# First stage of a graph convolution in another order: 64x98 one-hots for the degrees, the variances' root ahead of the degrees' root, range tables ahead of the row scales

## The chip, the cores and the metric

The kernel runs on one core of one Trainium2 chip. Its engines are TensorE (PE, with its weight loads as PEld), VectorE (DVE), ScalarE (ACT), GpSimd (POOL) and SyncE (SP, which here only starts DMAs). The metric is the device time of one execution in microseconds, median of several runs; lower is better.

## The reference

One layer of a graph network with 6250 nodes, 106250 directed edges (sorted by target, self loops among them) and 512 features, and behind it a mixture-of-experts layer. Cut to what the change touches:

```python
def _gcn_conv(x, edge_index, W, b):            # x has gone through _layernorm
    xw = x @ W.T
    loop = jnp.arange(n); row = concat([edge_index[0], loop]); col = concat([edge_index[1], loop])
    deg = jax.ops.segment_sum(jnp.ones_like(row), col, num_segments=n)
    dinv = jnp.where(deg > 0, jax.lax.rsqrt(deg), 0.0)
    msgs = (dinv[row] * dinv[col])[:, None] * xw[row]
    return jax.ops.segment_sum(msgs, col, num_segments=n) + b
def _layernorm(x, eps=1e-05):
    return (x - mean(x)) / sqrt(var(x) + eps)
x = x + gelu(batch_norm(_gcn_conv(_layernorm(x)))) + _layernorm(x)
x = x + experts(_layernorm(x))                 # top 4 of 16 experts and 2 shared ones
```

The first stage needs per node: its degree plus one, the root of that (dinv), the root of the row's variance (rstd), and from both the scale ysc = rstd * dinv with which each row of x is written to a table ytab in device memory, as a high and a low float16 half. The second stage gathers rows of ytab by edge and sums them by target.

## The kernel before

Nodes are padded to 49 tiles of 128 (T = 49). Edges are laid out as 896 columns of 128 (CPAD): dst_i holds the target of each edge, one chunk of 128 edges per column. Each engine has its own program, written out by hand; semaphores order them, no scheduler does.

**Degrees.** A node's number is split in a low and a high part. For groups of 28 chunks (OH) VectorE compares dst_l and dst_h with iota_rep and writes two one-hot tensors in the arena: oh_l, 128 low values x 28 chunks (L652, 3584 elements), and oh_h, 49 high values x 28 chunks (L654, 1372 elements). TensorE (L1290) then takes chunk c of both, one column per 28 elements, and adds oh_l[c].T @ oh_h[c] in one PSUM tile, so that the result has the degree of node 128 t + p at [p, t]. There are 32 groups and two buffers (b=2): VectorE writes group n+2 when TensorE is done with group n (s_ohused), TensorE starts a group when VectorE has both one-hots (s_oh). L1285 starts the sum with ones (the self term), L1292 ends it.

**Row statistics.** Beside that ScalarE sums rows of x and, with nmean, their squares (L1109), 49 each.

**Roots.** VectorE copies the degrees out (L664, s_degs), GpSimd raises them to the power -0.5 (L518, dinv), then VectorE's veps = ssq/D + EPS (L667) in the same way (L520, rstd). VectorE waits for both and makes dinv_ys, ysc and ybi (L670 to L672, s_ysc), on which ScalarE waits.

**Range tables.** From dst_rows (dr_i) VectorE works out which chunks each tile of targets needs: a shift and two reductions (L675 to L677), nine operations on candidates (L680 to L688), two transposes on TensorE (L1296), ten small operations (L691 to L701), four small matmuls (L1299 to L1302), and eleven more (L704 to L714). They stand on VectorE behind ybi and ahead of the rows; tab is what the gathers' loops are bounded by.

**Rows.** In 7 groups of 7 rows ScalarE writes the high half (L1123) of every row and the fp32 row z for the first Z_ACT = 4 of a group (L1125). VectorE writes z for the other three (L720) and then all seven low halves z - high (L727). SyncE stores each finished row in ytab (L372). ScalarE may write row k of the next group when VectorE has its low half and its store has landed. When all 49 are stored, ytab is released and the gathers start (first ScalarE's load of yself, L1138).

## Time and profile before

| | us |
|---|---|
| runs: lowest, median, highest of 3 | 2843.64, 2844.28, 2854.05 |
| span of the profiled execution | 2856.8 |
| from there: first stage, to the first use of ytab | 189.5 |
| gather stage, to about | 1383 |

The profiled execution's own time is given by its span: 12.5 us over the median. Busy shares of the span are PE 75%, DVE 57%, POOL 51%, PEld 48%, ACT 31%; they are means over stages with different limits. The first stage is 6.6% of the span, so one looks at its timeline and not at the shares. A matmul's end is modelled in the trace, its start is not. "Idle before, releaser" is the time that an engine stood still ahead of an instruction, and what ended it.

### The profile page before, as it was taken

To read this page: it belongs to the slowest core of one execution; us is meant where nothing else is said; L and a number is where in the kernel's file an instruction comes from. 1 tells how busy PE (TensorE), PEld (TensorE's weight loads), DVE (VectorE), ACT (ScalarE), POOL (GpSimd) and SP (SyncE) were. 2 spreads that over 40 slices of the span, in tenths; PEclk is the share of its full clock that TensorE was granted. 3 is DMA by queue.
4 is the path that set the end of the run, shared out by engine and by line. 5 is a ranking of instruction groups with operands and counts; after the bars stand their busy time and mean duration, and the time that the engine had idled before them with its cause. 6 is when DMAs were issued, how large, how long until landed. Compare 5 with 4: busy or idle time off the path is not lost.

```text
span 2856.8 us, 56178 instructions
## 1 busy us (share of the span) xinstructions
PE 2147.6 (75%) x13415; PEld 1360.4 (48%) x13416; DVE 1641.4 (57%) x4004; ACT 888.4 (31%) x1823; POOL 1463.3 (51%) x1596
## 2 busy tenths in 40 slices
PE   7416766767777666767588708699999999988887
PEld 7402433433333333333466602376767767655554
DVE  8663444443334444443588799456566666657666
ACT  8360101111010000100377600254544545533333
POOL 1227777777777777777244400233333333256665
PEclk9998888889887778888655555799999999999999
DMA  6077888887778888887244420565565555578887
GB/s 214 25 250 249 253 268 265 261 259 235 223 221 267 282 285 281 277 288 244 89 162 160 171 95 0 198 197 187 194 199 193 187 195 195 180 234 264 267 255 240
DMA packets 238023, 607.62 MB, mean 213 GB/s; under 512 B 31664, under 2 KB 50992, under 8 KB 233264
## 3 DMA queue, kind: packets, MB, share of 16 engines
q0 software_dynamic: 104960, 344.02, 39.1%
q1 hardware_dynamic: 96608, 193.88, 19.5%
q10 hardware_dynamic: 36432, 69.48, 6.8%
q8 instruction: 8, 0.13, 0.0%
q14 instruction: 15, 0.12, 0.0%
HBM read 471.98 MB, written 135.27 MB: 213 GB/s over the span
## 4 chain that ended last, share of the span: by engine, by line
PE 43%; issue 15%; DVE 15%; DMA 12%; POOL 9%; DVEq 3%; ACT 2%; POOLq 1%; ACTq 0%; SPq 0%; PEldq 0%
PE bank L1451 10%; PE bank L1469 10%; DMA arena<-ytab,idx 8%; PE bank L1325 7%; PE bank L1341 5%; POOL arena L531 4%; PE bank L1438 4%; DMA arena<-btab,idx 3%; DVE arena L1072 2%; POOL arena L624 2%; POOL r L552 2%; PE bank L1290 2%; PE bank L1509 1%; DVE sel L749 1%; PE bank L1429 1%
## 5 line engine op out<-in xcount | busy, mean ns | idle before, releaser
L531 POOL DMA_INDIRECT arena<-ytab,idx x896 | 870.0, 971 | 367.8 <-issue 175.4
L1325 PE MATMUL bank<-arena,sel 128*128 x1792 | 543.1, 436 | 310.3 <-POOLq L535 265.9
L1325 PEld LDWEIGHTS bank<-arena,sel 128*128 x1792 | 186.1, 104 | 642.5 <-issue 573.8
L747 DVE COPY idx<-src_i x448 | 86.0, 192 | 669.9 <-PE bank L1325 606.1
L1451 PE MATMUL bank<-big 128*128 128x256 f16 (+1 forms) x3792 | 437.6, 273 | 13.6 <-issue 12.3
L1451 PEld LDWEIGHTS bank<-big 128*128 128x128 f16 x3792 | 370.0, 98 | 91.2 <-issue 21.0
L1469 PE MATMUL bank<-big 128*128 128x512 f16 x1296 | 297.4, 379 | 0.5 <-DVE big L1007 0.5
L1147 ACT ACTIVATE agg_ts<-bank 128x512 f32<-128x512 f32 x49 | 29.3, 597 | 825.2 <-PE bank L1334 825.2
L595 POOL DMA_INDIRECT big<-xntab,idx x220 | 211.1, 959 | 125.7 <-POOL idx L591 89.1
L591 POOL COPY idx<-wraw 128x2 int32 (+1 forms) x110 | 20.2, 183 | 489.6 <-DVE big L997 331.2
L624 POOL DMA_INDIRECT arena<-btab,idx x196 | 202.1, 1031 | 119.2 <-DVE arena L1072 64.4
L749 DVE TENSOR_SCALAR sel<-iota,tbase,dst_f 128x128 f16 x896 | 262.8, 339 | 0.1
L1341 PE MATMUL bank<-agg_ts,w_sb 128*128 128x128 f32 x1568 | 203.8, 292 | 33.7 <-ACT agg_ts L1147 33.7
L1231 ACT ACTIVATE big<-bank,b1c,wex_s 128x256 f32<-128x256 f32 x216 | 121.9, 564 | 327.8 <-PE bank L1451 327.7
L1341 PEld LDWEIGHTS bank<-agg_ts,w_sb 128*128 128x128 f32 x1568 | 194.5, 206 | 47.9 <-ACT agg_ts L1147 47.9
L1007 DVE SCALAR_TENSOR_TENSOR big<-big,wex_s 128x256 f16<-128x256 f32 x216 | 104.6, 484 | 180.5 <-ACT big L1236 180.5
L1017 DVE SCALAR_TENSOR_TENSOR big<-bank,wex_s,big 128x512 f32<-128x512 f32 x216 | 152.2, 746 | 86.5 <-PE bank L1469 86.5
L1509 PE MATMUL bank<-big,arena 128*128 128x512 f16 x588 | 146.6, 403 | 46.4 <-DVE arena L1053 46.4
L1469 PEld LDWEIGHTS bank<-big 128*128 128x128 f16 x1296 | 118.6, 98 | 131.8 <-DVE big L1007 27.9
L1072 DVE SCALAR_TENSOR_TENSOR arena<-arena,wraw 128x512 f32<-128x512 f32 x196 | 148.1, 756 | 42.6 <-DMA arena<-btab,idx 22.8
L1438 PE MATMUL bank<-ident,big 128*128 128x128 f16 x2136 | 142.8, 220 | 30.3 <-DVE big L997 24.0
L1219 ACT ACTIVATE big<-bank 128x512 f16<-128x512 f16 x218 | 116.2, 582 | 144.7 <-PE bank L1438 144.7
(248 smaller groups left out, 2796.2 us busy)
## 6 DMA issues: line engine op xcount, KB each, us to landing
btab<-big ACTq DMA_DIRECT2D x108, 512.0 KB, 4.6
wraw<-in_w SPq DMA_DIRECT2D x72, 512.0 KB, 6.9
wtab<-wspl SPq DMA_DIRECT2D x18, 1024.0 KB, 5.2
big<-wtab SPq DMA_DIRECT2D x18, 1024.0 KB, 5.0
arena<-ytab,idx POOLq DMA_INDIRECT x896, 3.8
big<-in_x SPq DMA_DIRECT2D x7, 1792.0 KB, 18.5
ytab<-arena SPq DMA_DIRECT2D x49, 256.0 KB, 2.0
yself<-ytab ACTq DMA_DIRECT2D x49, 256.0 KB
```

The lines of the kernel that those rows point to most:

```text
L531: pool.indirect_dma_start(rows[:, k, :], None, ytab, bass.IndirectOffsetOnAxis(ap=idx[:, k:k + 1], axis=0)).then_inc(s_gather[q], 16)
L595: pool.indirect_dma_start(xg[:, j, q, :], None, xntab, bass.IndirectOffsetOnAxis(ap=idx2[:, j, q:q + 1], axis=0)).then_inc(s_xg[j][q], 16)
L624: pool.indirect_dma_start(yk[:, j, k, :], None, btab, bass.IndirectOffsetOnAxis(ap=idx4[:, j, k:k + 1], axis=0)).then_inc(s_yk[j], 16)
L749: nc.vector.tensor_scalar(sel[:, bass.ds(slot + q, 1), :], iota16[:, :].unsqueeze(1), tbase[:, bass.ds(t, 1)], dst_f[:, bass.ds(c + q, 1)] ...
L1017: nc.vector.scalar_tensor_tensor(y_s[:, j, q, :].unsqueeze(1), bank[4 + q][:, :].unsqueeze(1), unscale_2, b2r[:, bass.ds(e, 1), :], ALU.mu ...
L1072: V.scalar_tensor_tensor(acc[:, q, :], yk[:, q, k, :], wk[:, bass.ds(t, 1), k:k + 1].rearrange("p a k -> p (a k)"), acc[:, q, :], ALU.mult ...
L1325: mm = nc.tensor.matmul(agg_b[par][:, :], w, rows_flat[:, bass.ds(slot * (2 * D) + (2 * q + part) * D, D)], start=False, stop=False)
L1341: mm = nc.tensor.matmul(ht_ps[:, m, :], w_sb[:, k, m * P:(m + 1) * P], agg_ts[:, k, :], start=(k == 0), stop=(k == KD - 1))
L1438: mm = nc.tensor.transpose(dst[u][:, m, :], src[:, u * D + m * P:u * D + (m + 1) * P], ident16[:, :])
L1451: mm = nc.tensor.matmul(o, w1_parts[:, u, k, m * P:(m + 1) * P], x_hl[:, 0:nq, v, k, :], start=(k == 0 and u == 0 and v == 0), stop=(k == ...
L1469: mm = nc.tensor.matmul(bank[4 + q][:, :], v[:, m, q * P:(q + 1) * P], W2[:, u, m, :], start=(m == 0 and u == 0 and v is hh), stop=(m == K ...
L1509: mm = nc.tensor.matmul(bank[4 + q][:, :], v[:, u, q * P:(q + 1) * P], W2[:, part, u % KH, :], start=(u == 0 and part == 0 and v is hhs), ...
```

## The change

The low part of a node's number is 64 values and the high part 98 (LO, HI). So the one-hots of a group have 1792 and 2744 elements, the matmul's stationary operand has 64 columns and its moving one 98. The counts then stand as 64x98; VectorE copies them to SBUF (deg_lo), and three fp32 matmuls put the even columns in partitions 0 to 63, the odd ones in 64 to 127 (by to_upper, a shifted identity that GpSimd makes) and add the self term. veps moves from VectorE to GpSimd, and GpSimd takes the variances' root before the degrees'. On VectorE dst_f's cast moves behind the one-hots, the shift and the two reductions of the tables stand ahead of the wait for the degrees, the other table operations ahead of the wait for the two roots. Z_ACT goes from 4 to 3: ScalarE writes three z per group, VectorE four.

```diff
+LO, HI = 64, 2 * T
-Z_ACT = 4
+Z_ACT = 3
...
-        oh_l = arena[:, 0:2 * P * OH].rearrange("p (b j c) -> p b j c", b=2, c=OH)
-        iota_rep = arena[:, 2 * P * OH:3 * P * OH].rearrange("p (j c) -> p j c", c=OH)
-        oh_h = arena[:, 3 * P * OH:3 * P * OH + 2 * T * OH].rearrange("p (b j c) -> p b j c", b=2, c=OH)
+        oh_l = arena[:, 0:2 * LO * OH].rearrange("p (b j c) -> p b j c", b=2, c=OH)
+        oh_h = arena[:, 2 * LO * OH:2 * (LO + HI) * OH].rearrange("p (b j c) -> p b j c", b=2, c=OH)
...
@@ GpSimd
+            pool.affine_select(out=to_upper, in_=ones[0:LO, :], pattern=[[-1, P]], compare_op=ALU.is_equal,
+                               fill=0.0, base=LO, channel_multiplier=1).then_inc(s_const, 1)
...
+            pool.wait_ge(s_ssq, T)
+            pool.tensor_scalar(veps[:, :], ssq[:, :], 1.0 / D, EPS, ALU.mult, ALU.add).then_inc(s_veps, 1)
+            pool.wait_ge(s_veps, 1)
+            pool.tensor_tensor(rstd[:, :], veps[:, :], mhalf[:, :], ALU.pow).then_inc(s_rstd, 1)
             pool.wait_ge(s_degs, 1)
             pool.tensor_tensor(dinv[:, :], deg[:, :], mhalf[:, :], ALU.pow).then_inc(s_dinv, 1)
-            pool.wait_ge(s_veps, 1)
-            pool.tensor_tensor(rstd[:, :], veps[:, :], mhalf[:, :], ALU.pow).then_inc(s_rstd, 1)
@@ VectorE
-            link(nc.vector.tensor_copy(dst_f[:, :], dst_i[:, :]))
...
-            dve.wait_ge(s_deg, 1)
-            nc.vector.tensor_copy(deg[:, :], deg_ps[:, 0:T]).then_inc(s_degs, 1)
-
-            dve.wait_ge(s_ssq, T)
-            nc.vector.tensor_scalar(veps[:, :], ssq[:, :], 1.0 / D, EPS, ALU.mult, ALU.add).then_inc(s_veps, 1)
-            dve.wait_ge(s_dinv, 1)
-            dve.wait_ge(s_rstd, 1)
-            link(nc.vector.tensor_scalar(dinv_ys[:, :], dinv[:, :], 1.0 / YS, None, ALU.mult))
-            link(nc.vector.scalar_tensor_tensor(ysc[:, :], rstd[:, :], YS, dinv[:, :], ALU.mult, ALU.mult))
-            nc.vector.tensor_tensor(ybi[:, :], nmean[:, :], ysc[:, :], ALU.mult).then_inc(s_ysc, 1)
-            dve.wait_ge(s_ysc, 1)
-
             link(nc.vector.tensor_scalar(dr_i[:, :, :], dr_i[:, :, :], 7, None, ALU.logical_shift_right))
             link(nc.vector.tensor_reduce(mn[:, :], dr_i[:, :, :], AX.X, ALU.min))
             link(nc.vector.tensor_reduce(mx[:, :], dr_i[:, :, :], AX.X, ALU.max))
+            dve.wait_ge(s_deg, 1)
+            nc.vector.tensor_copy(deg_lo, deg_ps[0:LO, 0:HI]).then_inc(s_deglo, 1)
+            link(nc.vector.tensor_copy(dst_f[:, :], dst_i[:, :]))
+            dve.wait_ge(s_degp, 1)
+            nc.vector.tensor_copy(deg[:, :], deg_ps[:, HI:HI + T]).then_inc(s_degs, 1)
...
             nc.vector.tensor_tensor(rcol[:, 3:4], rcol[:, 2:3], rcol[:, 4:5], ALU.add).then_inc(s_rcol, 1)
+            dve.wait_ge(s_dinv, 1)
+            dve.wait_ge(s_rstd, 1)
+            link(nc.vector.tensor_scalar(dinv_ys[:, :], dinv[:, :], 1.0 / YS, None, ALU.mult))
+            link(nc.vector.scalar_tensor_tensor(ysc[:, :], rstd[:, :], YS, dinv[:, :], ALU.mult, ALU.mult))
+            nc.vector.tensor_tensor(ybi[:, :], nmean[:, :], ysc[:, :], ALU.mult).then_inc(s_ysc, 1)
+            dve.wait_ge(s_ysc, 1)
@@ TensorE
-                        mm = nc.tensor.matmul(deg_ps[:, 0:T], oh_l[:, k, :, c], oh_h[:, k, :, c], start=False, stop=False)
+                        mm = nc.tensor.matmul(deg_ps[0:LO, 0:HI], oh_l[:, k, :, c], oh_h[:, k, :, c], start=False, stop=False)
...
+            pe.wait_ge(s_deglo, 1)
+            by_half = deg_lo.rearrange("p (t a) -> p a t", a=2)
+            nc.tensor.matmul(deg_ps[:, HI:HI + T], ident[0:LO, :], by_half[:, 0, :], start=True, stop=False)
+            nc.tensor.matmul(deg_ps[:, HI:HI + T], to_upper, by_half[:, 1, :], start=False, stop=False)
+            nc.tensor.matmul(deg_ps[:, HI:HI + T], ones[0:1, 0:P], ones[0:1, 0:T], start=False, stop=True).then_inc(s_degp, 1)
```

VectorE's program behind the one-hots' loop, before (deg is the degrees' copy, wspl holds dr_i and the candidates):

```order
L664 COPY deg<-bank 128x49
L667 TENSOR_SCALAR veps<-ssq 128x49
L670 TENSOR_SCALAR dinv_ys<-dinv 128x49
L671 SCALAR_TENSOR_TENSOR ysc<-rstd,dinv 128x49
L672 TENSOR_TENSOR ybi<-nmean,ysc 128x49
L675 TENSOR_SCALAR wspl<-wspl 128x896
L676 TENSOR_REDUCE mn<-wspl 128x7
L677 TENSOR_REDUCE mx<-wspl 128x7
L680 TENSOR_TENSOR wspl<-iota_t,mn 128x343
```

and now:

```order
L672 TENSOR_SCALAR wspl<-wspl 128x896
L673 TENSOR_REDUCE mn<-wspl 128x7
L674 TENSOR_REDUCE mx<-wspl 128x7
L676 COPY arena<-bank 64x98
L677 CAST dst_f<-dst_i 128x896
L679 COPY deg<-bank 128x49
L682 TENSOR_TENSOR wspl<-iota_t,mn 128x343
L683 TENSOR_TENSOR wspl<-mx,iota_t 128x343
L684 TENSOR_TENSOR wspl<-wspl 128x343
L685 TENSOR_SCALAR mn<-chunk_id 128x7
```

The degrees' copy has become two with a cast between them, the shift and the reductions stand ahead of it, and the scales have gone from here; they follow at the end of the table operations, which before ran on into the operations on one row. VectorE around rcol, before:

```order
L699 TENSOR_SCALAR rcol_i<-rcol_i 49x1
L700 CAST rcol<-rcol_i 49x1
L701 TENSOR_TENSOR rcol<-rcol 49x1
L704 COPY rrow<-bank 1x147
L705 COPY tot<-bank 1x1
```

and now, with the scales between rcol and rrow:

```order
L702 CAST rcol<-rcol_i 49x1
L703 TENSOR_TENSOR rcol<-rcol 49x1
L706 TENSOR_SCALAR dinv_ys<-dinv 128x49
L707 SCALAR_TENSOR_TENSOR ysc<-rstd,dinv 128x49
L708 TENSOR_TENSOR ybi<-nmean,ysc 128x49
L712 COPY rrow<-bank 1x147
L713 COPY tot<-bank 1x1
```

Behind the last rcol operation VectorE now waits for both roots. GpSimd's program from its last constants to the gathers, before:

```order
L512 AFFINE_SELECT upper<-ones 128x128
L515 CAST ident<-ident 128x128
L518 TENSOR_TENSOR dinv<-deg,mhalf 128x49
L520 TENSOR_TENSOR rstd<-veps,mhalf 128x49
L523 TENSOR_LOAD toti
```

and now:

```order
L518 AFFINE_SELECT upper<-ones 128x128
L520 AFFINE_SELECT arena<-ones 64x128
L523 CAST ident<-ident 128x128
L526 TENSOR_SCALAR veps<-ssq 128x49
L528 TENSOR_TENSOR rstd<-veps,mhalf 128x49
L530 TENSOR_TENSOR dinv<-deg,mhalf 128x49
L533 TENSOR_LOAD toti
```

One select and veps are added, and the variances' root stands ahead of the degrees'.

## Rows read from the trace of the kernel before

**Rows 1.** Busy time by stretch: PE, PEld, DVE, ACT, POOL, each with count; then clock, DMA.

```profile
135.10:189.50 54.40, 0.00 (x0) 0.00 (x0) 42.38 (x70) 46.63 (x66) 0.00 (x0) 1.00 0.63 236
189.50:1383.00 1193.50, 826.18 (x3706) 430.13 (x3706) 489.10 (x1663) 117.41 (x295) 870.03 (x896) 0.85 0.80 255
```

**Rows 2.** Groups of instructions to 104.3 us: total busy us, mean ns; idle before.

```profile
L1290 PE MATMUL bank<-arena 128*128 128x49 f16 x896 | 87.7, 272 | 6.7 <-DVE arena L654 6.7
L1290 PEld LDWEIGHTS bank<-arena 128*128 128x128 f16 x896 | 81.8, 146 | 12.6 <-DVE arena L654 12.0
L652 DVE TENSOR_TENSOR arena<-arena,wspl 128x3584 f16<-128x3584 f16 x32 | 64.7, 2023 | 4.0 <-PE bank L1290 3.9
L654 DVE TENSOR_TENSOR arena<-arena,wspl 128x1372 f16<-128x1372 f16 x32 | 27.8, 867 | 0.0
```

**Rows 3.** Timeline of the first groups of one-hots: start us, length us, engine, line.

```profile
9.05 2.03 DVE L652 TENSOR_TENSOR arena<-arena,wspl 128x3584 f16<-128x3584 f16 x1
11.92 5.49 PE L1290 MATMUL bank<-arena 128*128 128x49 f16 x56 [2.04 <-DVE arena L654]
14.83 2.02 DVE L652 TENSOR_TENSOR arena<-arena,wspl 128x3584 f16<-128x3584 f16 x1 [0.24 <-PE bank L1290]
17.69 2.56 PEld L1290 LDWEIGHTS bank<-arena 128*128 128x128 f16 x28 [0.50 <-DVE arena L654]
```

**Rows 4.** Single lines (ns min/median/max), and timeline stretches, of later matmuls.

```profile
L1438 PEld LDWEIGHTS bank<-ident,big x2136: 97/98/151, 1819.6 to 2832.4; 128*128 128x128 f16 x195
L1438 PE MATMUL bank<-ident,big x2136: 219/219/314, 1819.6 to 2832.5; 128*128 128x128 f16 x195
...
2208.28 1.06 PE L1438 MATMUL bank<-ident,big 128*128 128x128 f16 x16
...
L1389 PE MATMUL bank<-gate,arena x392: 366/374/397, 1407.9 to 1640.3; 128*128 128x16 f32 x196
...
1500.39 1.78 PEld L1389 LDWEIGHTS bank<-gate,arena 128*128 128x128 f32 x8 [0.49 <-ACT arena L1185]
```

**Rows 5.** Timeline at the end of the degrees.

```profile
104.47 0.21 DVE L664 COPY deg<-bank 128x49 f32<-128x49 f32 x1 [2.98 <-PE bank L1292]
104.77 8.23 POOL L518 TENSOR_TENSOR dinv<-deg,mhalf 128x49 f32<-128x49 f32 x1 [95.60 <-DVE deg L664]
121.27 0.19 DVE L670 TENSOR_SCALAR dinv_ys<-dinv 128x49 f32<-128x49 f32 x1 [16.49 <-POOL rstd L520]
```

**Rows 6.** Timeline of ScalarE, the last square.

```profile
88.46 0.18 ACT L1109 ACTIVATION_READ_ACCUMULATOR wraw<-big,nmean  x1
```

**Rows 7.** Single lines, and timeline, of VectorE beside GpSimd in the normalization.

```profile
L552 POOL TENSOR_TENSOR r<-ve,mhalf x49: 583/967/1079, 1399.3 to 1632.5; 128x1 f32<-128x1 f32 x49
...
L848 DVE SCALAR_TENSOR_TENSOR nb<-mv,r x49: 1211/1219/1225, 1399.9 to 1633.4; 128x1 f32<-128x1 f32 x49
...
1457.99 1.26 POOL L557 TENSOR_TENSOR sel<-arena 128x512 f32<-128x512 f32 x1
1458.06 1.22 DVE L848 SCALAR_TENSOR_TENSOR nb<-mv,r 128x1 f32<-128x1 f32 x1 [0.44 <-POOL r L552]
```

**Rows 8.** Timeline of the range tables on VectorE.

```profile
121.98 0.63 DVE L675 TENSOR_SCALAR wspl<-wspl 128x896 int32<-128x896 int32 x1
...
124.88 0.52 DVE L680 TENSOR_TENSOR wspl<-iota_t,mn 128x343 f32<-128x343 f32 x1
...
131.76 0.15 DVE L701 TENSOR_TENSOR rcol<-rcol 49x1 f32<-49x1 f32 x1
...
132.68 0.30 DVE L704 COPY rrow<-bank 1x147 f32<-1x147 f32 x1 [0.77 <-PE bank L1302]
```

**Rows 9.** Timeline of the rows' start.

```profile
135.13 1.46 DVE L720 TENSOR_SCALAR arena<-big,ysc,ybi 128x512 f32<-128x512 f32 x3
136.51 4.29 DVE L727 TENSOR_TENSOR arena<-arena 128x512 f16<-128x512 f32 x7
...
139.69 0.81 ACT L1123 ACTIVATE arena<-big,ybi,ysc 128x512 f16 x1 [9.85 <-DVE arena L727]
```

More of the change, by code:

```diff
@@ L323, in gnn_ffn @@
         s_deg = sem("s_deg")
+        s_deglo = sem("s_deglo")
+        s_degp = sem("s_degp")
         s_degs = sem("s_degs")
@@ L491, in link @@
                 pool.wait_ge(s_pool, n[0])
-            pool.iota(iota_rep[:, :, :], [[1, P], [0, OH]], base=0, channel_multiplier=0,
+            pool.iota(iota_rep[:, :, :], [[1, HI], [0, OH]], base=0, channel_multiplier=0,
                       allow_small_or_imprecise_dtypes=True).then_inc(s_const, 1)
@@ L651, in onehots @@
                 c = bass.ds(i * 2 * OH + k * OH, OH)
-                nc.vector.tensor_tensor(oh_l[:, k, :, :], iota_rep[:, :, :],
-                                        dst_l[:, c].unsqueeze(1).to_broadcast([P, P, OH]), ALU.is_equal).then_inc(s_oh, 1)
-                nc.vector.tensor_tensor(oh_h[:, k, :, :], iota_rep[:, 0:T, :],
-                                        dst_h[:, c].unsqueeze(1).to_broadcast([P, T, OH]), ALU.is_equal).then_inc(s_oh, 1)
+                nc.vector.tensor_tensor(oh_l[:, k, :, :], iota_rep[:, 0:LO, :],
+                                        dst_l[:, c].unsqueeze(1).to_broadcast([P, LO, OH]), ALU.is_equal).then_inc(s_oh, 1)
+                nc.vector.tensor_tensor(oh_h[:, k, :, :], iota_rep[:, :, :],
+                                        dst_h[:, c].unsqueeze(1).to_broadcast([P, HI, OH]), ALU.is_equal).then_inc(s_oh, 1)
             for k in range(2):
@@ L1283, in _ @@
         def _(pe):
-            pe.wait_ge(s_const, 13)
-            nc.tensor.matmul(deg_ps[:, 0:T], ones[0:1, 0:P], ones[0:1, 0:T], start=True, stop=False)
+            pe.wait_ge(s_const, 14)
+            nc.tensor.matmul(deg_ps[0:LO, 0:HI], zero16[:, 0:LO], zero16[:, 0:HI], start=True, stop=False)
             with pe.Fori(0, NB // 2) as i:
@@ L1289, in _ @@
                     for c in range(OH):
-                        mm = nc.tensor.matmul(deg_ps[:, 0:T], oh_l[:, k, :, c], oh_h[:, k, :, c], start=False, stop=False)
+                        mm = nc.tensor.matmul(deg_ps[0:LO, 0:HI], oh_l[:, k, :, c], oh_h[:, k, :, c], start=False, stop=False)
                     mm.then_inc(s_ohused, 1)
-            nc.tensor.matmul(deg_ps[:, 0:T], zero16[:, 0:P], zero16[:, 0:T], start=False, stop=True).then_inc(s_deg, 1)
+            nc.tensor.matmul(deg_ps[0:LO, 0:HI], zero16[:, 0:LO], zero16[:, 0:HI], start=False, stop=True).then_inc(s_deg, 1)
+            pe.wait_ge(s_deglo, 1)
[3 more added lines that the diff above has]
+            nc.tensor.matmul(deg_ps[:, HI:HI + T], ones[0:1, 0:P], ones[0:1, 0:T], start=False, stop=True).then_inc(s_degp, 1)
             pe.wait_ge(s_rng, 1)
```

10 lines of the change are left out of this document (7 added, 3 removed).

## The prediction

> **What bounds the kernel now.** I read the busy time by stretches first [rows 1]: behind 189.5 us come the gathers, where GpSimd issues 870 us of indirect DMAs in 1193 us. Then I followed the timeline up to there; it is one chain with hardly any overlap between its parts. Everything behind 189.5 us starts on the finished ytab, so what the first stage saves is taken off the end one for one.
>
> In the first stage four things follow each other. (1) Degrees, 9.05 to 104.5: VectorE writes one-hots, TensorE contracts them, 32 groups of 28 chunks. VectorE is busy 92.5 us of it, TensorE 87.7 [rows 2], and both wait a little in every pair of groups [rows 3]: 2.91 us pass from a group's first matmul (11.92) to the one-hots that reuse its buffer (14.83), and 2.86 from there to the next matmuls on it (17.69). That ring, not either engine, sets some 5.79 us per pair. (2) Two roots on GpSimd, 8.2 us each, for which VectorE waits 16.49 us [rows 5]. (3) Range tables on VectorE [rows 8] while ScalarE, from 121.98 on, runs 11 passes and then stops for 9.85 us, since VectorE comes to the first rows only at 135.13 [rows 9]. (4) Six more groups of seven rows, ScalarE at 11 passes per group: 66 passes in 46.63 us busy [rows 1], 0.706 each. The squares end at 88.64 [rows 6], so the variances' root could run 24 us earlier than it does.
>
> **One-hots.** VectorE's 3584 elements take 2.023 us, 1372 take 0.867 [rows 2]: a slope of 0.523 ns and 0.15 us fixed. So 1792 take 1.09 and 2744 take 1.58 us. Starts lie 0.08 us closer than durations: a group falls from 2.74 to 2.52 us, a pair on VectorE alone to 5.03. TensorE's spacing is the open price. Today 28 loads of 128 columns take 2.56 us, each 0.146, so pairs of load and matmul follow at 89 ns [rows 2, 3]. Contiguous operands run at 56 ns for 128 moving columns, load hidden [rows 4]; here both operands step by 56 bytes. Low end: 98 contiguous columns, 43 ns. If loads set the 89 ns (0.70 ns a column) and moving columns cost the same, 98 of them are 68 ns. If load and matmul share a path, 162 columns against 177 give 81 ns. If the 49 moving columns set it, 98 cost 178 ns. The load itself is 48 ns longer than a contiguous one [rows 2, 4], so the step is paid on loads for certain; I take 75 ns, between 68 and 81, and keep 43 and 178. The ring then is 27 x 0.075 + 0.52 on TensorE and 2.66 on VectorE: 5.20 us per pair, not 5.79.
>
> The first one-hot starts 0.7 us earlier, as dst_f's cast leaves (the shift L675 on the same 896 elements takes 0.63 and some 0.03 to the next [rows 8]). GpSimd's extra select is covered by its shorter iota and by the 2.6 us until the first group is ready. Alone, the one-hots would end at 8.3 + 15 x 5.20 + 5.1 (the last pair waits for nothing) = 91.4. Before they end at 104.47 less 2.98, 101.5 [rows 5].
>
> **The root beside the one-hots.** At 88.64 GpSimd starts veps (0.2 to 0.5 us, between a small GpSimd copy and its 512-wide operation; I take 0.3) and then 8.2 us of root. The trace says what GpSimd and VectorE do to each other: a 128x1 VectorE operation with two SBUF inputs, L848, takes 1.219 us in all 49 executions, because L557 runs on GpSimd, and both end within 0.03 us; a one-element root on GpSimd takes 0.58 us alone and 0.97 where L852 runs [rows 7]. So the later starter waits for the whole of the earlier one. The one-hot operation has two SBUF inputs and the root reads SBUF: I let the root stop VectorE for 8.2 us, with veps and turnarounds 8.6. The one-hots end at 100.0.
>
> The Trainium skill says so more sharply: "SBUF — State Buffer", section "Who interferes with whom", lets a VectorE instruction with two SBUF inputs contend with a GpSimd instruction that reads SBUF, and whichever starts first blocks the other for its whole length. By that rule both overlaps that this change wants (root beside one-hots, tables beside root) are not had. Rows 7 agree for a streaming operation; no row shows a long root doing it.
>
> **Degrees to root.** The shift and two reductions now stand ahead of the wait: 2.9 us (121.98 to 124.88 [rows 8]), beside TensorE's last group (2.5); 0.3 is uncovered. Then VectorE copies the 64x98 counts (0.2), TensorE does three fp32 matmuls (0.7, as four small ones and their hand-over take 131.91 to 132.68 [rows 8]) with dst_f's 0.7 us cast beside them, VectorE copies again (0.2): 1.2 us more than the one copy of before. The degrees' root is asked for at 104.2, about where it stands today (104.77 [rows 5]), but it is now the only one behind it.
>
> **Tables beside the root.** One table operation (0.52) gets in first, then the root holds the port from 104.7 to 112.9. The tables' remaining 6.5 us (7.03 from L680 to L701 [rows 8], less the one) follow it, and only behind them VectorE waits for the roots and makes ysc and ybi, 0.75. ScalarE's rows start at 120.2, not 121.98: 1.8 us saved. Without the tables' place in front it would have been 113.7, so VectorE's program order now costs what the overlap was to bring.
>
> **Rows.** From ybi VectorE needs 2.5 us to the first z (132.68 to 135.13 [rows 8, 9]); before it needed 13.15, from 121.98. With four z of 0.46 us (three take 135.13 to 136.51) and then 3.18 us from the first low half to ScalarE's next pass (136.51 to 139.69: low half, store, landing [rows 9]), ScalarE's second group starts 7.5 us behind its first, not 17.7: 10.2 saved. Each of the six groups that follow has 10 passes of 0.706 us (7.06), not 11 (7.76): 4.2 saved. VectorE's group grows to 4 x 0.46 + 7 x 0.61 (seven in 4.29) + 0.3 = 6.4 us, still below 7.06; the first low half starts some 3.1 us into a group and is stored 3.18 later, 0.8 before its buffer is wanted. The tail behind the last pass (186.3 to 189.5) stays.
>
> **Sum.** 1.8 + 10.2 + 4.2 = 16.2 us against the profiled execution's span of 2856.8. That span lies 12.5 above the median of the runs, 2844.28; an absolute saving carries over: 2828.1. Within this case: at 68 ns VectorE sets the pair (5.03), the one-hots end at 89, the shift may slip in ahead of the root and the reductions, which have one input, run beside it: 22 us saved. At 81 ns it is 14, and at an unchanged 89 ns 10.5. So 2822 to 2834.
>
> **Rivals.** *The root does not hold the port* (0.17). For: rows 7 show streaming operations, and a root is mostly arithmetic, 8.2 us for 49 elements. Then its end, 88.64 + 0.5 + 8.2 = 97.4, is later than the degrees (95.2 + 1.3) and sets the second root: 105.6, tables hidden, rows from 106.4. Saved 15.6 + 14.4 = 30 us: 2814.
>
> *Moving columns set the spacing* (0.10), the slower side: L1290 on TensorE. At 178 ns a group is 28 x 0.178 + 0.25 = 5.2 us and TensorE alone needs 167 us; the block hides partly (3 us left), rows start at 199, 77 later, less 14.4: 63 slower, 2907. For: each matmul lasts 272 ns [rows 2], where a contiguous one would take about 184 (219 for 128 columns, less 79 columns at 0.44 [rows 4]). Against: in a stream that waits for weights, L1389, the matmul's time includes that wait (374 ns for 16 columns), so 272 proves nothing. The kernel gets slower from about 105 ns of spacing.
>
> *Narrow weights load slowly* (0.06). The dearest load in the trace is fp32's, 8 in 1.78 us, so 207 ns for 128 columns [rows 4]; 64 of them would be 104 ns. TensorE then needs 6.3 us a pair, and the saving is gone: 2843. The Trainium skill has the reason: "TensorE: Matmul & The Clock Gate", section "Weight-path perf modes — Fast Weight Load (FWL) and DoubleRow", grants the fast load only to weights of 128 columns that are not fp32. Whether the loads here use it no row tells.
>
> **Numbers.** Forecast 0.60, the three rivals 0.17, 0.10 and 0.06; 0.07 is left for what I don't see. About 0.5% (14 us) is what a measurement of this kernel can tell from no change. The forecast's own range straddles it: two thirds lie beyond. Faster: 0.40 + 0.17 + 0.02 = 0.59; same: 0.20 + 0.06 + 0.03 = 0.29; slower: 0.12. The range takes in the forecast, the free root and the slow weights, with 3 us below 2814 for the row stage: 2811 to 2845; it leaves out the wide moving operand.
>
> **What would show it.** In the changed profile: groups of 28 at 75 ns, pairs at 5.20 us; one VectorE one-hot (or the shift) of some 9 to 10 us near 90 us, ending with the first long root; one table operation of over 8 us beside the second; rows from 120; ScalarE's stop shrunk from 9.85 to about 0.5 us; 10 passes per group at 7.05 us; gathers from 173.3. VectorE operations of normal length beside the roots would prove the first rival, matmuls of over 350 ns the second, loads of over 100 ns spacing the third. A pair at 5.6 us would mean that the spacing did not move. If ScalarE stopped inside the row groups, the stores would be what I missed.

## The result, and the profile after

| | before | after |
|---|---|---|
| median of the runs, us | 2847.07 (2843.64 to 2854.05, 4) | 2896.61 (2895.68 to 2896.79, 4) |
| span of the profiled execution, us | 2856.8 | 2894.8 |
| first use of ytab (yself load), us | 189.51 | 230.12 |

The ratio is 1.0169 (95% interval 1.0152 to 1.0185): the changed kernel is slower by some 50 us, where the forecast was 2828 and the range ended at 2845. The first stage accounts for 40.6 us (230.12 less 189.51). The interval puts the whole at 43 to 53 us; what goes beyond 40.6 is not in the two profiles. Behind the yself load 2667.3 us pass before and 2664.7 after, and in the fourteen profiled executions whose yself load I read (these two and twelve of the kernels below) this part lies between 2653 and 2672 without order. So marks in the first stage tell more than a single time, and I read both.

Where do the 40.6 us come from? First the groups of instructions to 165 us, the answer to [rows 2] (total busy us, mean ns; idle before):

```profile
L1298 PE MATMUL bank<-arena 128*64 128x98 f16 x896 | 154.0, 349 | 3.5 <-DVE arena L663 3.5
L1298 PEld LDWEIGHTS bank<-arena 128*64 128x64 f16 x896 | 153.6, 197 | 3.7 <-DVE arena L663 3.7
L663 DVE TENSOR_TENSOR arena<-arena,wspl 128x2744 f16<-128x2744 f16 x32 | 50.6, 1582 | 0.0
L661 DVE TENSOR_TENSOR arena<-arena,wspl 128x1792 f16<-128x1792 f16 x32 | 35.0, 1093 | 67.0 <-PE bank L1298 66.9
```

VectorE's operations have the lengths that were worked out (1.09 and 1.58 us) but wait 67 us for TensorE, against 4.0 [rows 2]. TensorE is busy without a gap; the chain of waits has the whole loop as one piece:

```profile
11.14 153.97 PE bank L1298 x896
```

153.97 us for 896 matmuls is 171.8 ns each, against 89 before (from the loads; 93 from the matmuls, as e3 below shows) and 75 in the forecast. The roots come next (timeline; GpSimd and VectorE; answers to [rows 5, 8]):

```profile
89.41 1.61 DVE L663 TENSOR_TENSOR arena<-arena,wspl 128x2744 f16<-128x2744 f16 x1
89.67 9.43 POOL L528 TENSOR_TENSOR rstd<-veps,mhalf 128x49 f32<-128x49 f32 x1
93.22 1.09 DVE L661 TENSOR_TENSOR arena<-arena,wspl 128x1792 f16<-128x1792 f16 x1 [2.20 <-PE bank L1298]
94.22 1.58 DVE L663 TENSOR_TENSOR arena<-arena,wspl 128x2744 f16<-128x2744 f16 x1
...
165.42 0.25 DVE L676 COPY arena<-bank 64x98 f32<-64x98 f32 x1 [4.41 <-PE bank L1300]
...
167.51 0.21 DVE L679 COPY deg<-bank 128x49 f32<-128x49 f32 x1 [1.30 <-PE bank L1305]
...
167.80 8.39 POOL L530 TENSOR_TENSOR dinv<-deg,mhalf 128x49 f32<-128x49 f32 x1 [68.69 <-DVE deg L679]
168.18 0.52 DVE L683 TENSOR_TENSOR wspl<-mx,iota_t 128x343 f32<-128x343 f32 x1
...
176.22 0.19 DVE L706 TENSOR_SCALAR dinv_ys<-dinv 128x49 f32<-128x49 f32 x1 [1.57 <-POOL dinv L530]
```

Neither root stops VectorE: one-hots of 1.09 and 1.58 to 1.61 us lie beside the first, and beside the second all table operations have their length of before (0.52); VectorE has 1.57 us left to wait. The rows, the answer to [rows 9]:

```profile
176.94 0.82 ACT L1131 ACTIVATE arena<-big,ybi,ysc 128x512 f16<-128x512 f32 x1 [88.06 <-DVE ybi L708]
...
179.38 1.92 DVE L728 TENSOR_SCALAR arena<-big,ysc,ybi 128x512 f32<-128x512 f32 x4
...
184.39 0.82 ACT L1131 ACTIVATE arena<-big,ybi,ysc 128x512 f16 x1 [0.27 <-DVE arena L735]
```

ScalarE's stop has shrunk from 9.85 [rows 9] to 0.27 us; its second group starts 7.45 us behind the first.

In marks: counts on VectorE 60.95 us later (165.42 against 104.47); the hand-over to deg adds 2.09; from deg to ScalarE's rows 9.43 us instead of 17.51, 8.08 saved; from there to the yself load 53.18 instead of 67.53, 14.35 saved. 60.95 + 2.09 - 8.08 - 14.35 = 40.6.

**The clock in the loop.** The profile's clock column shows 1.00 through the whole loop of both kernels. That is no measurement: the column has 1.00 wherever the trace holds no clock record, and the first record is a rise to full speed at 204.2 us before and at 246.4 after. How long a matmul lasts tells the level. e13, a kernel of the experiments below, has records from 17.25 us on. Groups of its loop at 11 to 14 us (no record yet), 62 to 64 (granted clock 0.50) and 26 to 40 (1.00):

```profile
L1298 PE MATMUL bank<-arena 128*128 128x98 f16 x34 | 3.1, 280 | 5.9 <-DVE arena L662 5.8
L1298 PE MATMUL bank<-arena 128*128 128x98 f16 x27 | 2.4, 280 | 1.0 <-DVE arena L662 1.0
L1298 PE MATMUL bank<-arena 128*128 128x98 f16 x166 | 8.8, 209 | 6.1 <-DVE arena L662 6.1
```

Ahead of its first record TensorE ran at the lower level (1.2 GHz, where 2.4 is full speed). For the changed kernel the last of the three fp32 matmuls behind the loop says the same; timeline of it, of the same one in e13 (granted clock 0.50), and in e6 (1.00 by a record that begins at 16.86 us):

```profile
166.75 0.65 PE L1305 MATMUL bank<-ones 1*128 1x49 f32 x2
94.40 0.65 PE L1305 MATMUL bank<-ones 1*128 1x49 f32 x2
100.27 0.42 PE L1306 MATMUL bank<-ones 1*128 1x49 f32 x2
```

So the loops of both kernels ran at the lower level, and the clock is not what parts them. The same holds for the loops of e3, e4 and e8, whose first records are rises at 246.9, 199.6 and 229.5 us.

### The profile page after: what moved, and what is told of

The parts are those of the page before. It is cut to its first block, busy times and chain, and to the rows that moved or that the text cites. A ratio compares the mean times of both kernels' runs of the same rounds, so it can differ in the third digit from the quotient of the medians.

```text
span 2894.8 us, 56199 instructions
## 1 busy us (share of the span) xinstructions
PE 2215.5 (77%) x13420; PEld 1439.3 (50%) x13421; DVE 1638.4 (57%) x4011; ACT 886.3 (31%) x1816; POOL 1465.7 (51%) x1598
## 4 chain that ended last, share of the span: by engine, by line
PE 44%; issue 14%; DVE 14%; DMA 13%; POOL 9%; DVEq 4%; ACT 2%; POOLq 1%; ACTq 0%; SPq 0%; PEldq 0%
PE bank L1464 10%; PE bank L1482 10%; DMA arena<-ytab,idx 9%; PE bank L1338 6%; PE bank L1298 5%; PE bank L1354 5%; POOL arena L541 4%; PE bank L1451 3%; DMA arena<-btab,idx 2%; DVE arena L1080 2%; POOL arena L634 2%; POOL r L562 2%; PE bank L1522 1%; DVE sel L757 1%; DVE st L847 1%
## 5 line engine op out<-in xcount | busy, mean ns | idle before, releaser
L1338 PE MATMUL bank<-arena,sel 128*128 x1792 | 533.2, 429 | 312.3 <-POOLq L545 264.4
L1354 PE MATMUL bank<-agg_ts,w_sb 128*128 128x128 f32 x1568 | 210.5, 298 | 33.7 <-ACT agg_ts L1155 33.7
L1354 PEld LDWEIGHTS bank<-agg_ts,w_sb 128*128 128x128 f32 x1568 | 201.2, 212 | 48.6 <-ACT agg_ts L1155 48.6
L1451 PE MATMUL bank<-ident,big 128*128 128x128 f16 x2136 | 142.8, 220 | 28.3 <-DVE big L1005 22.9
```

Of the source, the lines that this page charges most:

```text
L1338: mm = nc.tensor.matmul(agg_b[par][:, :], w, rows_flat[:, bass.ds(slot * (2 * D) + (2 * q + part) * D, D)], start=False, stop=False)
L1354: mm = nc.tensor.matmul(ht_ps[:, m, :], w_sb[:, k, m * P:(m + 1) * P], agg_ts[:, k, :], start=(k == 0), stop=(k == KD - 1))
L1451: mm = nc.tensor.transpose(dst[u][:, m, :], src[:, u * D + m * P:u * D + (m + 1) * P], ident16[:, :])
```

## The experiments

The theory after this result, M: **moving columns** set the spacing at 1.75 ns each where they step by 56 bytes, and roots leave VectorE alone. Its rivals: W, narrow **weights** (64 columns, not 128) load slowly; O, the new **order** does something to the loop.

**Each half alone.** e1 is the changed kernel with the matmuls of before, e2 the kernel before with the matmuls of the change.

```diff
# e1: changed kernel; the three fp32 matmuls and deg_lo go too
-nc.tensor.matmul(deg_ps[0:LO, 0:HI], oh_l[:, k, :, c], oh_h[:, k, :, c], ...)   # 64x98
+nc.tensor.matmul(deg_ps[:, 0:T], oh_l[:, k, :, c], oh_h[:, k, :, c], ...)       # 128x49
```

> The changed kernel's order, tables and row stage (ScalarE with 3 rows of 7), but the degree matmuls again 128x49. Theory M (the 98 strided moving columns set the spacing of the changed matmuls, and no root holds VectorE): spacing back at 89 ns, degrees copied at about 103.8 us, and from there to the issue of the self-loop row DMA 62.6 us as in the changed kernel, so at about 166.4 us against 189.51 before: 23.1 us saved, 2824 us, ratio 0.992. My predicted theory (the root of the variances holds VectorE for 8.2 us, tables not hidden beside the degrees' root, another 6.5 us): about 15 us less saved, 2839 us. If the reordering itself lengthened the degree loop (theory O): spacing stays near 172 ns and the time near 2896 us.

Measured: 2823.32 us, ratio 0.9896 (0.9873 to 0.9920). The loop is back at 87.6 us busy, and the yself load is issued at 166.61, 22.9 us earlier than before (23.1 expected). The kernel before had a median of 2852.8 in this comparison. The order alone is a gain, and the root beside one-hots of VectorE again shows nothing but normal lengths: 8.24 us for the root from 89.44, then 0.86 and 2.01 to 2.11 for the one-hots.

> The kernel before with the degree matmuls 64x98 alone, its order and its 4 rows of 7 on ScalarE kept. Theory M or W: spacing near 172 ns, degree stage 61 to 63 us longer, plus 1.2 us for the rearrangement: 2847 + 62.5 = 2909 to 2911 us, ratio 1.022. Theory O (the new order slows the matmuls, not their form): spacing near 75 ns and about 2836 us.

Measured: 2920.27 us, ratio 1.0236 (1.0219 to 1.0253), yself load at 253.04, 63.5 us later than before. The time is some 9 us above the expected 2909 to 2911, and the kernel before, at 2852.8 in this comparison, has 5.7 of them. Its matmuls again have a mean of 349 ns and 154.0 us busy. O falls. The order saves 22.9 us with either form (253.04 less 230.12, 189.51 less 166.61): the halves add up.

**What the columns cost.** In e3 and e4 each of four source lines does a quarter of the 896 matmuls in a form of its own, 14 in a row:

```diff
-for c in range(OH): matmul(deg_ps[:, 0:T], oh_l[:, k, :, c], oh_h[:, k, :, c])
+for c in range(OH // 2): matmul(deg_ps[0:w, 0:m], columns(k, w, w_step, c), columns(k, m, m_step, c))
```

> The kernel before with its degree matmuls in four forms, a quarter of them each on a line of its own: stationary x moving columns 128x49, 64x49, 128x98 and 64x98, all read with the step of 28 elements (56 bytes). The counts are not the degrees, so the output is not the reference's and the later stages see other values; the spacings are what counts. Theory M (moving columns set it): 89, 89, 172, 172 ns. Theory W (64 columns of weights load slowly): 89, 172, 89, 172 ns. Additive (weights columns cost as well): 89, about 75, 172, about 158 ns. Price of a moving column by M: (172 - 89) / 49 = 1.7 ns.

Timeline of e3, TensorE; L1294 is 128x49, L1296 64x49, L1300 128x98, L1302 64x98:

```profile
62.53 1.48 PE L1294 MATMUL bank<-arena 128*128 128x49 f16 x14
63.94 1.95 PE L1296 MATMUL bank<-arena 128*64 128x49 f16 x14
65.82 2.63 PE L1300 MATMUL bank<-arena 128*128 128x98 f16 x14
68.38 2.66 PE L1302 MATMUL bank<-arena 128*64 128x98 f16 x14
```

A block's length less one matmul's (mean 273, 305, 353, 354 ns), over 13, is the spacing: 93, 127, 175 and 177 ns. None of the three lists of expectations holds. M is right about 98 columns, whose spacing is the same with either width of weights. But the second line shows W as well: with 49 moving columns, 64 columns of weights are 34 ns *slower* than 128. Two prices then, and the larger one shows.

> The kernel before with its degree matmuls in four forms, all 128x49, a quarter each on its own line: moving contiguous with stationary at step 28; moving at step 28 with stationary contiguous; stationary at step 28 with moving at step 4 (8 bytes) and at step 8 (16 bytes). Output is not the reference's. Theory M: the spacing follows the moving operand's step: about 40 to 75 ns with it contiguous (the load of 128 strided weights is then next), 89 ns with only the weights contiguous, and with step 4 or 8 between. Theory W (the strided weights set it): 89 with contiguous moving, about 43 with contiguous weights, 89 at step 4 and 8.

Timeline of e4; all 128x49; L1294 has its moving columns contiguous, L1296 its weights, L1300 and L1302 have moving steps of 8 and 16 bytes:

```profile
60.87 1.10 PE L1294 MATMUL bank<-arena 128*128 128x49 f16 x14 [0.30 <-DVE arena L654]
61.79 1.37 PE L1296 MATMUL bank<-arena 128*128 128x49 f16 x14
63.59 1.09 PE L1300 MATMUL bank<-arena 128*128 128x49 f16 x14 [0.43 <-DVE arena L654]
64.50 1.49 PE L1302 MATMUL bank<-arena 128*128 128x49 f16 x14
```

Means of one are 242, 263, 242 and 275 ns; spacings 66, 85, 65 and 93 ns. With cheap moving columns the load of 128 weights at 56 bytes is next, at 65. With contiguous weights 49 moving columns cost 85, or 1.74 each. A step of 16 bytes is as dear as one of 56, one of 8 bytes is not.

> The kernel before with its degree matmuls in four forms, a quarter each on a line of its own (stationary columns at step x moving columns at step, in elements): 64 at 4 x 98 at 4; 98 at 28 x 64 at 28; 64 at 28 x 98 at 4; 128 at 4 x 49 at 4. Output is not the reference's. Theory M with a separate price W of narrow strided weights: first form 50 to 127 ns (it tells whether narrow weights are slow at a short step as well), second 64 x 1.75 = 112 ns if moving sets it or 127 ns if the fast load is lost below 128 columns, third 127 ns (weights as in e3's second form), fourth at most 65 ns. Theory M alone: 50, 112, 50, 50.

Timeline of e8; the second and third blocks wait for nothing:

```profile
62.83 1.45 PE L1294 MATMUL bank<-arena 128*64 128x98 f16 x14 [0.33 <-DVE arena L654]
64.21 2.86 PE L1296 MATMUL bank<-arena 128*98 128x64 f16 x14
67.00 1.96 PE L1300 MATMUL bank<-arena 128*64 128x98 f16 x14
68.90 0.85 PE L1302 MATMUL bank<-arena 128*128 128x49 f16 x14
```

Less means of 271, 370, 320 and 229 ns: 91, 192, 126 and 48 ns. Together with e3 this settles the size of W: a load of 64 columns at 56 bytes costs 126 or 127 ns under 98 moving columns at 8 bytes as under 49 at 56, one of 98 columns 192, so 1.95 ns a column, while 128 columns cost 65 in all (all at the lower clock level). The form with 98 columns as weights and 64 moving would have been even worse than the change.

**Layout.** If the step is what costs, a layout in sub-blocks of 4 chunks (step of 8 bytes) should give the split its gain. e6 does that to the changed kernel, e7 to e1:

```diff
-oh_l = arena[...].rearrange("p (b j c) -> p b j c", b=2, c=OH)
+oh_l = arena[...].rearrange("p (b g j c) -> p b g j c", b=2, g=OH // SG, c=SG)     # SG = 4
-matmul(..., oh_l[:, k, :, c], oh_h[:, k, :, c], ...)
+matmul(..., oh_l[:, k, c // SG, :, c % SG], oh_h[:, k, c // SG, :, c % SG], ...)
```

> The changed kernel with its one-hots laid out in sub-blocks of 4 chunks, so that TensorE reads both operands with a step of 4 elements (8 bytes), not 28 (56 bytes). Theory M (the 1.75 ns per moving column are the price of a step of 16 bytes and more): TensorE's spacing falls below 95 ns, VectorE's one-hots set the pair at 5.03 us, and the time is order only less 16 x 0.76 plus 1.2 = 2812 us. Theory M and W (64 columns of weights cost 127 ns whatever the step): pair about 7.6 us, about 2853 us. If VectorE pays for inner runs of 4 elements, its one-hots show it and the gain is smaller.

Measured: 2825.58 us, ratio 0.9912 (0.9887 to 0.9936), yself load at 163.26, 3.4 us earlier than e1. 56 matmuls take 5.24 us, so 90 ns; VectorE still waits 0.43 us in every pair, which takes 5.52 us, not 5.03. The expected 2812 us and 11 us against e1 were missed, since 90 ns still hold VectorE up. VectorE doesn't pay for the short runs (a pair of one-hots of 2.67 us). The clock is not what brought 172 down to 90: the first 56 matmuls of e6, ahead of its rise at 16.86 us, take 5.24 us as well, and e8's first form has 91 at the lower level.

> Order only (128x49 matmuls) with the same sub-blocks of 4. TensorE's spacing 65 ns or less (e4's third form had 65 with weights at step 28). If VectorE's prices stay (2.02 and 0.87 us), VectorE alone sets the pair, 5.5 us instead of 5.79: about 4.6 us less than order only, 2819 us. If it pays for the short runs, e.g. a quarter more, pair 7.0 us and 2842 us.

Measured: 2824.78 us, ratio 0.9896 (0.9876 to 0.9915), and the yself load at 166.74, the time of e1. The one-hots did what was expected: VectorE runs without a gap, and the degrees are copied at 98.61 instead of 104.02. But the gain is gone behind it. GpSimd's timeline:

```profile
88.18 8.27 POOL L519 TENSOR_SCALAR veps<-ssq 128x49 f32<-128x49 f32 x1 [83.53 <-ACT wraw L1108]
96.53 8.23 POOL L521 TENSOR_TENSOR rstd<-veps,mhalf 128x49 f32<-128x49 f32 x1
104.75 8.18 POOL L523 TENSOR_TENSOR dinv<-deg,mhalf 128x49 f32<-128x49 f32 x1
```

veps, 0.24 to 1.1 us in most of these kernels, takes 8.27 us: it ends at 96.45, 0.10 us behind the shift (95.73 to 96.34), VectorE's first operation after the row of one-hots. So the two engines do exclude each other, only the other way round than I had forecast, and the roots follow late and in a row (2819 us were expected). Two runs test that.

**VectorE and GpSimd.** e12 is e7 with the shift and the two reductions, which have one input, ahead of the last pair of one-hots instead of behind it.

```diff
-with dve.Fori(1, NB // 2) as i: ...one-hots
+with dve.Fori(1, NB // 2 - 1) as i: ...one-hots
 link(nc.vector.tensor_scalar(dr_i...)); link(nc.vector.tensor_reduce(mn...)); link(nc.vector.tensor_reduce(mx...))
+for k in range(2): ...one-hots of the last pair
```

> The 128x49 kernel with sub-blocks, whose GpSimd operation veps took 8.27 us while VectorE ran one-hots without a gap. Here the three table operations with one input (shift and two reductions, 2.8 us) stand ahead of the last pair of one-hots instead of behind it, near 90.3 us. Theory L (VectorE's two-input operations in an unbroken row keep GpSimd out, and a root once started needs nothing of them): veps ends in the shift at about 90.5, the root runs beside the last one-hots at 8.2 to 9.4 us, both of normal length; degrees copied at about 98.9, their root 99.3 to 107.7, rows from 108.5 instead of 113.7: 5 us less, 2819 us. If the long veps had another cause, rows stay at 113.7.

```profile
88.30 2.29 POOL L519 TENSOR_SCALAR veps<-ssq 128x49 f32<-128x49 f32 x1 [83.65 <-ACT wraw L1111]
90.67 8.23 POOL L521 TENSOR_TENSOR rstd<-veps,mhalf 128x49 f32<-128x49 f32 x1
...
92.77 5.53 DVE L655 TENSOR_TENSOR arena<-arena,wspl 128x3584 f16<-128x3584 f16 x4
```

veps ends at 90.59, again 0.10 us behind the shift (89.88 to 90.49); the root then runs beside four unbroken one-hots (92.77 to 98.30) that have their normal length. Rows start at 109.64 instead of 113.68, the yself load is at 162.69, 4.05 us earlier; 2822.64 us, ratio 0.9902 (0.9872 to 0.9932). The degrees came at 100.10, 1.2 later than expected, which is the difference to 5 us.

e9 puts a streaming addition of 128x1024 behind e1's first root; its result is used by nobody.

> The order-only kernel (128x49), with one streaming addition of 128x1024 fp32 behind the variances' root on GpSimd, beside the one-hots or the tables (its result is not used). Theory L (a streaming operation holds the port for its length, a root does not): the addition takes about 2.5 us (1.26 for 512 elements), and one two-input operation of VectorE or the addition itself shows a stretch longer by up to 2.5 us, the root 8.2 to 9.4 and the one-hots beside it normal. If nothing holds the port in this stage, both have their lengths.

```profile
97.46 0.87 DVE L658 TENSOR_TENSOR arena<-arena,wspl 128x1372 f16<-128x1372 f16 x1
98.24 2.02 DVE L656 TENSOR_TENSOR arena<-arena,wspl 128x3584 f16<-128x3584 f16 x1
...
99.84 2.65 POOL L523 TENSOR_TENSOR sel<-big 128x1024 f32<-128x1024 f32 x1
100.18 3.03 DVE L658 TENSOR_TENSOR arena<-arena,wspl 128x1372 f16<-128x1372 f16 x1
```

The one-hot that meets the addition takes 3.03 us, not 0.87, and both end within 0.7 us; the six that start beside the 9.88 us root of the same run take 0.96 (the first), 0.86 to 0.87 and 2.01 to 2.03. A streaming operation holds VectorE, a root of 49 elements does not. What it does wait for shows in its own length. In the changed kernel a one-hot is under way when the root starts at 89.67 and ends 1.34 us later (89.41 + 1.61); the root takes 9.43, 1.20 more than the 8.23 of e12. In e9 the one-hot under way ends 1.78 us after the root's start, and the root takes 1.65 more. In e1 the root starts 0.07 us ahead of a one-hot, takes 8.24, and the one-hot 2.11 instead of 2.02. By these lengths a root and a one-hot meet only at the root's start. 2831.5 us in one run, yself load at 168.89, 2.3 us behind e1.

**How many rows on ScalarE.** e5 is e1 with Z_ACT = 4 again.

> The reordered kernel with 128x49 matmuls (the run order only), with 4 instead of 3 rows of 7 on ScalarE. If 11 passes of 0.706 us per group are what bounds the row stage, as forecast, its seven groups become 0.7 us longer each: 4.9 us more than order only, 2828 us. If VectorE bounds it already, no difference (2823 us).

Measured: 2832.16 us, ratio 0.9922 (0.9898 to 0.9945), yself load at 171.09, 4.5 us behind e1. The passes on ScalarE bound the row stage, as forecast (4.9 us expected).

**Which operand, and what comes next.** e10 is e6 with 128 columns in each load: low and high one-hots of a sub-block stand side by side, and the load runs on into the high ones.

```diff
-matmul(deg_ps[0:LO, 0:HI], oh_l[:, k, c // SG, :, c % SG], oh_h[:, k, c // SG, :, c % SG], ...)
+matmul(deg_ps[:, 0:HI], oh[:, k, c // SG, 0:P, c % SG], oh[:, k, c // SG, LO:LO + HI, c % SG], ...)
```

> The kernel with sub-blocks and 64x98 counts, but each load reads 128 columns of weights: the 64 of the low one-hots and, behind them in the same sub-block, the first 64 of the high ones (their product lands in rows of the bank that nobody reads). If the price of narrow weights (91 ns for 64 columns at step 4) comes from their not being 128 columns, the spacing falls to 49 to 60 ns and VectorE sets the pair: its four operations took 5.10 us where the pair took 5.52, so the one-hots end 16 x 0.42 = 6.7 us earlier, near 90.5. If it comes from the step or the chunk layout, spacing stays at 91 ns or rises with the columns. Since VectorE then has no gap, its operations should hold GpSimd's small veps off until they end (as in the 128x49 kernel with sub-blocks, 8.27 us for veps), and the two roots follow each other: rows from about 90.5 + 0.5 + 2 x 8.3 = 107.7 against 110.2, so 2 to 3 us less than with narrow weights, 2823 us. If the free root holds: rows from 106.

Measured: 2829.75 us, ratio 0.9912 (0.9889 to 0.9936), yself load at 163.60, as e6; 2823 us were expected. Mean load 117 ns instead of 138, but 50 matmuls in 4.77 us, still 92 ns: at 8 bytes the 98 moving columns set the spacing (0.93 ns each). The expected fall to 49 to 60 ns was wrong; 49 columns at 8 bytes in e8 cost 48, which fits. veps, which was expected to be held off, took 0.28 us.

e11 is e10 with one root, of (variance + eps) x degree, ahead of the rows, and both single roots beside them.

```diff
+pool.tensor_tensor(dinv[:, :], veps[:, :], deg[:, :], ALU.mult)
+pool.tensor_tensor(ysc[:, :], dinv[:, :], mhalf[:, :], ALU.pow)        # the rows wait for this alone
```

> The kernel with full weights, and the two roots on the rows' path replaced by one: GpSimd takes the root of (variance + eps) x degree, from which the rows' scale comes; the degrees' root and the variances' root follow beside the row stage. Rows from about degrees (95) + 0.3 + 8.3 + 0.6 = 104.2, 3.5 us earlier than with two, 2819 us. Against: the two roots behind might hold VectorE in the row stage or delay the tables; then rows are later or VectorE's low halves show operations of several us.

Measured: 2826.33 us, ratio 0.9911 (0.9885 to 0.9937), but the yself load at 165.01, 1.4 us behind e10. The degrees came at 102.09, 0.97 later than in e10, and there the variances' root had ended at 97.63, so it held up nothing; the product adds 0.44 from the degrees to the rows. The row stage takes 53.05 us in both, so two roots beside it cost it nothing.

Last, sub-blocks of 2 chunks, a step of 4 bytes: e13 (of e10), e14 (of e11), e15 (of e6, 64 columns in each load).

```diff
-SG = 4
+SG = 2
```

> The 64x98 kernel with loads of 128 columns, its sub-blocks now of 2 chunks, so that both operands step by 4 bytes. Moving columns by their step: 1.75 ns at 16 bytes and more, 0.93 at 8 bytes; if the rate halves again (0.45 to 0.5), the spacing is 44 to 50 ns, TensorE waits for VectorE, whose four operations set the pair at 5.10 us: one-hots end at 90.0, degrees on VectorE at 94.5. The variances' root (started at 88.5 to 90.5, as GpSimd gets in) ends by 99, the degrees' by 107.4, rows on ScalarE from 108.1, against 110.55 with 8 bytes. If the rate stays 0.93, spacing 91 and nothing moves. If VectorE pays for runs of 2, its operations are longer than 1.09 and 1.58.

> The same as with full weights, but 64 columns of weights in each load, at a step of 4 bytes. If a load of fewer than 128 columns is slow by its width, the spacing lies above that of full weights: 64 columns cost 127 ns at 56 bytes and at most 91 at 8 bytes, where the moving columns alone gave 91; I expect 64 x 0.9 to 1.1 = 58 to 70 ns. If only the step counted, both have 44 to 50 ns.

```profile
59.37 1.48 PE L1298 MATMUL bank<-arena 128*128 128x98 f16 x28 [0.99 <-DVE arena L662]
```

```profile
59.59 1.48 PE L1299 MATMUL bank<-arena 128*64 128x98 f16 x28 [1.03 <-DVE arena L663]
```

The first row is e13, the second e15: 28 matmuls in 1.48 us, (1.48 - 0.209) / 27 = 47 ns in both, at full clock. Moving columns cost 0.48 each, and the load of 64 columns hides under that, against my 58 to 70. At the lower level e13 has (2.4 - 0.28) / 26 = 82 ns (the second of its three rows above), against 91 with 8 bytes: only at full clock does 4 bytes halve the price of 8. TensorE now waits for VectorE. e13: 2822.61 us, ratio 0.9892 (0.9872 to 0.9912), degrees at 95.16, yself load at 160.25. e15: 2829.96 in one run, 161.07; its veps took 2.18 us where e13's got in at once (0.25).

> The same with one root, of (variance + eps) x degree, ahead of the rows. With 8 bytes it gained nothing (rows from 111.96 against 110.55), since the degrees came at 102 and the variances' root had long ended. If the degrees now come at 94.5, two roots in a row end at 107.4 and the one at 94.9 + 0.4 + 8.4 = 103.7: rows from 104.4, 3.7 us earlier than with two; the yself load at 104.4 + 53.05 = 157.5, 32 us earlier than before, ratio about 0.989. If the degrees stay at 101 or later, no gain again.

```profile
95.50 0.21 DVE L685 COPY deg<-bank 128x49 f32<-128x49 f32 x1 [1.30 <-PE bank L1311]
```

```profile
95.86 0.41 POOL L530 TENSOR_TENSOR dinv<-veps,deg 128x49 f32<-128x49 f32 x1 [6.69 <-DVE deg L685]
96.36 8.42 POOL L532 TENSOR_TENSOR ysc<-dinv,mhalf 128x49 f32<-128x49 f32 x1
104.76 8.18 POOL L533 TENSOR_TENSOR dinv_ys<-deg,mhalf 128x49 f32<-128x49 f32 x1
```

Measured: 2816.78 us (5 runs), ratio 0.9875 (0.9854 to 0.9895), yself load at 158.44: 31.1 us earlier than before and 8.2 earlier than e1. It beats the kernel before and the changed one; from e1 the intervals of the ratios don't part it, the marks do.

## Why the prediction was wrong

**The step that failed.** "The load itself is 48 ns longer than a contiguous one [rows 2, 4], so the step is paid on loads for certain; I take 75 ns, between 68 and 81". The spacing was 172. The step in memory is paid on loads, but more on moving columns, and the dearer of the two shows. All that the forms gave, in ns between matmuls (step in bytes behind the @; at the lower clock level where nothing else stands):

| weights | moving | spacing | set by |
|---|---|---|---|
| 128 @56 | 49 @2 or @8 | 66, 65 | load |
| 128 @2 | 49 @56 | 85 | moving, 1.74 a column |
| 128 @56 | 49 @56 or @16 | 93, 93 | moving, and some 8 more with both dear |
| 64 @56 | 49 @56 or 98 @8 | 127, 126 | load, 1.97 a column |
| 128 or 64 @56 | 98 @56 | 175, 177 (172 in the changed kernel) | moving, 1.75 to 1.8 |
| 98 @56 | 64 @56 | 192 | load, 1.95 |
| 64 @8 | 98 @8 | 91; full clock 90 | moving, 0.93 |
| 128 @8 | 98 @8 | full clock 92 | moving, 0.93 |
| 128 @8 | 49 @8 | 48 | moving, 0.98 |
| 128 @4 | 98 @4 | 82; full clock 47 | moving, 0.84; 0.48 |
| 64 @4 | 98 @4 | full clock 47 | moving, 0.48 |

The 75 ns came from rows at two clock levels. The contiguous load of 98 ns and the 56 ns for 128 contiguous columns [rows 4] are from a stretch at full clock, the loop's loads of 146 from the lower level. In e13 one and the same load lasts 98 ns at full clock and 140 at 0.50, so a difference of 48 ns says next to nothing of the step; and 98 columns cost 82 ns at the lower level even at 4 bytes, so 75 was out of reach there. What 56 bytes cost at full clock no run shows.

The upper bound, 178 ns, was the right value. I set it aside because L1389's matmuls include a wait for weights, so that a matmul of 272 ns "proves nothing". That was no argument against it: the load's duration of 146 ns, which I took as proof, says as little: in e4 the same load shows 166 ns at a spacing of 66. A duration inside a full stream can't be split into causes, and 0.10 was too little for a bound that no row spoke against.

**The root and the port.** "I let the root stop VectorE for 8.2 us" fell: one-hots and table operations beside roots have their normal length within 0.1 us in all runs. The basis in [rows 7] is real but is about a streaming operation; e9 shows that here as well (3.03 us for 0.87). The Trainium skill, "SBUF — State Buffer", section "Who interferes with whom", lets whichever starts first block the other for its whole length. The measurement agrees for the addition and differs for the root, whose 9.4 us leave VectorE's two-input operations alone; by the root's lengths in the changed kernel, e9 and e1 the two engines meet only at its start. The other direction shows in e7, over more than one instruction: veps on GpSimd stood for 8.27 us behind an unbroken row of one-hots. But such a row does not always keep it out. In the changed kernel, e6, e10, e11, e13 and e14 veps ended 0.10 us behind a one-hot, with the next one already running. What decides that is not shown.

**The tables.** "Not hidden" followed from the same step and fell with it; they end 1.5 us before the root.

**The hand-over** of the 64x98 counts was put at 1.2 us and took 2.09: the three fp32 matmuls held VectorE for 1.30 us here and for 0.62 in e6. That is the clock: they last as long here as in e13, where 0.50 is granted (0.65 us for the last two), and 0.42 at e6's 1.00. In e11 the level falls at 101.43 us, as the third begins, and the wait is 0.82.

**What held.** The one-hots' lengths; the shift of the first one-hot (8.49 us for 9.05, 0.56 instead of 0.7); the rows: 7.45 us for 7.5 to the second group, 14.35 us saved for 14.4, and e5's 4.5 us for one pass more in each of seven groups. The free root and the dear moving columns were two rivals, priced each alone: 2814 and 2907. Both came true at once. The second's 63 us still held 3 us of a blocked VectorE and 6.5 of tables behind the root, and 167 us of TensorE with a hand-over in each group, where the loop took 154: 63 - 3 - 6.5 - 13 = 40.5, and 40.6 were measured; that they agree to 0.1 is luck, as the hand-over alone was 0.9 us longer than its term.

**Narrow weights.** The third rival put them at 104 ns, worked out from fp32 loads; they cost 127 at this step, hidden here under 172. At 8 and 4 bytes the load of 64 hides under 90 and 47. The Trainium skill, "TensorE: Matmul & The Clock Gate", section "Weight-path perf modes — Fast Weight Load (FWL) and DoubleRow", grants the fast load only to 128 columns. The trace agrees: 128 columns 65 ns, 64 columns 127, 98 columns 192, all at 56 bytes and the lower level.

## What to carry to other kernels

Where one-hots or other tiles are laid out for VectorE with the contraction chunk innermost, TensorE pays for the step on each column; count moving columns times the price at their step before trading width for height, and try a layout with runs of 2 or 4 in between, which VectorE did not charge for here. Do not compare a matmul's or load's length across stretches of unlike clock, and where the trace has no clock record yet, take the level from a form whose length is known at both. When an engine's bound is removed, look at who may have lived in its gaps: in e7 GpSimd's small operation stood for 8.27 us once VectorE no longer waited for TensorE. And when two rivals are independent, price them together too.
